# Unrolled first stage, earlier state update in the hyperbolic projection, and batch totals from an eighth tile

## What was changed

The class Front goes; its work for the first stage is written out there, without loops on the engines, with three buffers of x instead of two, with the row copies of batch b and the statistics of batch b+1 interleaved on VectorE, and with the root of batch b+1 taken on ScalarE at the end of batch b. In the hyperbolic projection results() is split into take() and results(), update() into a part of three tiles ahead of results(b) and a part of four behind it, now for batch b+2, and the root of the next variance is taken before the squares. In routing the buffer of choices has an eighth tile of zeros, so the running sums over tiles give the batch's total as an eighth column group, and the seven matmuls for the total go.

```diff
+        DEEP = 3
+        x = sb("gp_x", [P, DEEP, T, D])
+        stats = sb("gp_stats", [P, T, 6])
+        mv = sb("gp_mv", [P, 2, T, 2])
+        sd = sb("gp_sd", [P, T])
+        rstd = sb("gp_rstd", [P, 2, T])
+        shift = sb("gp_shift", [P, 2, T])
+        xn = sb("gp_xn", [P, T, D])
+        xt = sb("gp_xt", [P, T, D])
+        x_loaded = [sem(f"gp_x_loaded{q}") for q in range(DEEP)]
+        stats_made, mv_made, sd_made, rstd_made, shift_made, xn_made, turned, xt_made = (sem(s) for s in (
+            "gp_stats_made", "gp_mv_made", "gp_sd_made", "gp_rstd_made", "gp_shift_made", "gp_xn_made", "gp_turned", "gp_xt_made"))
...
-                def work(b, pair, p, more):
-
-                    f.scales(dve, nc, b, p)
-                    if more:
-                        f.moments(dve, nc, b + 1, pair + p, 1 - p)
-                    dve.wait_ge(rows_stored[p], 16 * pair + 16)
+                def stats_of(b, lo, hi):
+
+                    dve.wait_ge(x_loaded[b % DEEP], 16 * (b // DEEP + 1))
+                    if b:
+                        dve.wait_ge(mv_made, b)
+                    for i in range(lo, hi):
+                        op = v.bn_stats(stats[:, i, :], x[:, b % DEEP, i, :])
+                    if hi == T:
+                        op.then_inc(stats_made, 1)
+
+                def moments(b):
+
+                    dve.wait_ge(stats_made, b + 1)
                     for i in range(T):
-                        dve.wait_ge(projected, 1 + b * T + i + 1)
-                        v.tensor_copy(rows[:, p, i, :], c.bank[2 + i % 2][:, 0:A_ROW])
-                        op = v.tensor_copy(c.dst_score[:, bass.ds((b * T + i) * HEADS, HEADS)], c.bank[2 + i % 2][:, A_ROW:A_ROW + HEADS])
-                        op.then_inc(rows_copied, 1)
+                        op = v.bn_aggr(mv[:, b % 2, i, :], stats[:, i, :])
+                    op.then_inc(mv_made, 1)
+
+                def scales(b):
+
+                    dve.wait_ge(sd_made, b + 1)
+                    v.reciprocal(rstd[:, b % 2, :], sd[:, :]).then_inc(rstd_made, 1)
+                    dve.wait_ge(rstd_made, b + 1)
+                    v.scalar_tensor_tensor(shift[:, b % 2, :], mv[:, b % 2, :, 0], -1.0, rstd[:, b % 2, :], ALU.mult, ALU.mult).then_inc(shift_made, 1)
+
+                def work(b):
+
+                    if b >= 2:
+                        dve.wait_ge(rows_stored[b % 2], 16 * (b // 2))
+                    for i in range(T):
+                        dve.wait_ge(projected, b * T + i + 1)
+                        v.tensor_copy(rows[:, b % 2, i, :], c.bank[2 + i % 2][:, 0:A_ROW])
+                        n = b * T + i
+                        v.tensor_copy(c.dst_score[:, n * HEADS:(n + 1) * HEADS], c.bank[2 + i % 2][:, A_ROW:A_ROW + HEADS]).then_inc(rows_copied, 1)
+                        if b + 1 < NB:
+                            if i < 4:
+                                stats_of(b + 1, 2 * i, min(2 * i + 2, T))
+                            if i == 4:
+                                moments(b + 1)
+                            if i == 5:
+                                scales(b + 1)
...
+                def deviation(b):
+
+                    act.wait_ge(mv_made, b + 1)
+                    nc.scalar.activation(sd[:, :], mv[:, b % 2, :, 1], ACT.Sqrt, bias=c.eps[:, 0:1]).then_inc(sd_made, 1)
+
+                deviation(0)
+                for b in range(NB):
+                    act.wait_ge(shift_made, b + 1)
+                    for i in range(T + 1):
+                        if i < T:
+                            if b:
+                                act.wait_ge(turned, (b - 1) * T + i + 1)
+                            nc.scalar.activation(xn[:, i, :], x[:, b % DEEP, i, :], ACT.Identity,
+                                                 bias=shift[:, b % 2, i:i + 1], scale=rstd[:, b % 2, i:i + 1]).then_inc(xn_made, 1)
+                        if i >= 1:
+                            if b:
+                                act.wait_ge(projected, (b - 1) * T + i)
+                            act.wait_ge(turned, b * T + i)
+                            nc.scalar.copy(xt[:, i - 1, :], c.bank[(i - 1) % 2][:, 0:D]).then_inc(xt_made, 1)
+                    if b + 1 < NB:
+                        deviation(b + 1)
...
+                for b in range(NB - 2):
+                    if b + DEEP < NB:
+                        sp.wait_ge(xn_made, (b + 1) * T)
+                        load(b + DEEP)
+                    store(b)
...
-                def update(b):
+                def update(b, lo, hi):
 
                     dve.wait_ge(x_biased, b + 1)
-                    for i in range(T):
+                    for i in range(lo, hi):
                         dve.wait_ge(mixed, b * T + i + 1)
                         now = x[:, b % DEEP, i, :]
                         v.tensor_tensor(now, now, c.bank[4 + i % 4][:, 0:D], ALU.add).then_inc(x_mixed, 1)
+
+                def moments(b):
...
-                def results(b):
+                def take(b):
 
                     for i in range(T):
                         dve.wait_ge(projected, b * T + i + 1)
@@ -1659,6 +1621,9 @@
                         v.tensor_copy(said[:, i, :], c.bank[2 + i % 2][:, D:D + 3]).then_inc(raw_made, 1)
                     dve.wait_ge(raw_made, (b + 1) * T)
                     v.tensor_tensor(biased[:, :, :], said[:, :, :], att_bias[:, :].rearrange("p (o r) -> p o r", o=1).broadcast_to([P, T, 3]), ALU.add).then_inc(biases_added, 1)
+
+                def results(b):
...
-                update(0)
+                AHEAD = 3
+                update(0, 0, T)
+                moments(0)
+                scales(0)
+                update(1, 0, T)
+                moments(1)
                 for b in range(NB):
-                    scales(b)
+                    take(b)
                     if b + 1 < NB:
-                        update(b + 1)
+                        scales(b + 1)
+                    if b + 2 < NB:
+                        update(b + 2, 0, AHEAD)
                     results(b)
+                    if b + 2 < NB:
+                        update(b + 2, AHEAD, T)
+                        moments(b + 2)
...
+                    if b + 1 < NB:
+                        root_variance(b + 1)
                     for i in range(T):
                         act.wait_ge(raw_made, b * T + i + 1)
                         nc.scalar.activation(act_junk[:, :], raw[:, i, :], ACT.Square, accum_out=square[:, i:i + 1]).then_inc(squared, 1)
@@ -1718,8 +1695,6 @@
                     act.wait_ge(biases_added, b + 1)
                     nc.scalar.activation(ez[:, :], biased[:, :, 0], ACT.Exp, scale=-1.0).then_inc(ez_made, 1)
                     nc.scalar.activation(norm[:, :], square[:, :], ACT.Sqrt).then_inc(norm_made, 1)
-                    if b + 1 < NB:
-                        root_variance(b + 1)
...
-                    v.tensor_tensor(base[:, 1 - b % 2, :], base[:, b % 2, :], c.bank[4][:, P:P + REGIONS], ALU.add)
+                    v.tensor_tensor(base[:, 1 - b % 2, :], base[:, b % 2, :], c.bank[4][:, T * REGIONS:(T + 1) * REGIONS], ALU.add)
...
+                v.memset(chosen[:, T, :, :], 0.0)
...
-                    t.matmul(c.bank[4][:, 0:T * REGIONS], before[:, :], chosen[:, :, :, :].rearrange("p t k e -> p (t k e)"), start=True, stop=False, skip_group_check=True)
+                    t.matmul(c.bank[4][:, 0:(T + 1) * REGIONS], before[:, :], chosen[:, :, :, :].rearrange("p t k e -> p (t k e)"), start=True, stop=False, skip_group_check=True)
                     for i in range(T):
                         tokens = chosen[:, i:i + 1, :, :].rearrange("p t k e -> p t (k e)")
-                        if i < T - 1:
-                            t.matmul(c.bank[4][:, (i + 1) * REGIONS:T * REGIONS].rearrange("p (t r) -> p t r", r=REGIONS), c.ones[:, :], tokens.broadcast_to([P, T - 1 - i, REGIONS]),
-                                     start=False, stop=(i == T - 2), skip_group_check=True)
-                    for i in range(T):
-                        op = t.matmul(c.bank[4][:, P:P + REGIONS], c.ones[:, :], chosen[:, i, :, :].rearrange("p k e -> p (k e)"), start=(i == 0), stop=(i == T - 1), skip_group_check=True)
+                        op = t.matmul(c.bank[4][:, (i + 1) * REGIONS:(T + 1) * REGIONS].rearrange("p (t r) -> p t r", r=REGIONS), c.ones[:, :], tokens.broadcast_to([P, T - i, REGIONS]),
+                                      start=False, stop=(i == T - 1), skip_group_check=True)
                     op.then_inc(counted, 1)
```

More of the change, by code:

```diff
@@ L239, in schedule_and_project @@
         rows_stored = [rows_stored0, rows_stored1]
-        f = Front(nc, ctx, "gp")
+        DEEP = 3
[10 more added lines that the diff above has]
+            "gp_stats_made", "gp_mv_made", "gp_sd_made", "gp_rstd_made", "gp_shift_made", "gp_xn_made", "gp_turned", "gp_xt_made"))
         dst_in = sb("dst_in", [P, KC, P], I32)
@@ L289, in _, with load @@
             def _(sp):
```

(77 more changed lines are left out.)

## The computation

```python
def reference(x, src, dst, ...):                   # x: 12500 x 256, 200,000 edges
    h = _layernorm(x)
    # layer 0, graph: h @ W to 4 heads of 32, a_src/a_dst scores, softmax over each node's edges
    x = x + gat(h, src, dst)
    # layer 0, slices: slice softmax weights (8 heads x 64), pooled tokens, attention, spread back
    x = x + slice_attention(_layernorm(x))
    # layer 1, graph
    h_raw = _layernorm(x) @ W.T + b
    h = h_raw / norm(h_raw) * sigmoid(_layernorm(x) @ mag_w.T + mag_b) * 1.5
    agg = edge_softmax_sum(h[src], scores)
    x = x + clip_to_ball(tanh(norm(h + agg)) * (h + agg) / norm(h + agg))
    # layer 1, experts: top 2 of 8 by gate logits, softmax of the two
    t = _layernorm(x)
    x = x + sum_over_top2(share * (relu(t @ W1[e] + b1[e]) @ W2[e] + b2[e]))
    return x
```

## Baseline

| what | before |
|---|---|
| median of the runs | 6862.9 us |
| profiled execution: time, span | 6870.39 us, 6868.6 us |
| first stage, first to last normalise | 25.2 to 190.0 us |
| hyperbolic projection, first to last raw row | 3137.6 to 3455.1 us |
| routing, first to last choice of experts | 5679.8 to 5940.4 us |
| granted TensorE clock at 100-180, 3200-3400, 5700-5900 us | 0.88, 0.98, 0.50 |
| DMA share in these windows | 0.50, 0.58, 0.77 |
| TensorE busy in these windows | 52.37 of 80, 170.83 of 200, 140.70 of 200 us |
| VectorE busy in these windows | 40.70 of 80, 109.45 of 200, 141.38 of 200 us |

### One profiled run, no edit

One profiled execution on the slowest core, in us unless ns is written; L12 is line 12 of the kernel. 1 busy time (PEld: TensorE's weight loads), 2 busy tenths in 40 slices (PEclk: granted clock), 3 DMA queues, 4 the chain that ended last, 5 costly groups with the idle time before them and its releaser, 6 DMA issues. The chain is left out here.

```text
span 6868.6 us, 104091 instructions
## 1 busy us (share of the span) xinstructions
PE 4862.3 (71%) x22643; PEld 3582.3 (52%) x22644; DVE 4359.8 (63%) x15679; ACT 2370.7 (35%) x5002; POOL 3892.1 (57%) x3787
## 2 busy tenths in 40 slices
PE   5577777777777549978846666666666647489998
PEld 5355555555555436746724333433333436488888
DVE  5576667767776667854556666666666667444444
ACT  4333333333333214524533332333233336322222
POOL 0677777777777420001157777777777735534444
PEclk8555555555555579979967777777777775599999
DMA  4322222222222252215534344333333448444444
GB/s 116 85 58 58 59 58 58 58 58 59 58 58 58 64 155 89 97 59 187 173 94 107 106 107 107 106 106 106 107 106 106 106 117 252 149 69 68 68 68 62
DMA packets 470542, 649.16 MB, mean 95 GB/s; under 512 B 116180, under 2 KB 355477, under 8 KB 470069
## 3 DMA queue, kind: packets, MB, share of 16 engines
q0 software_dynamic: 173680, 387.99, 24.2%
q1 hardware_dynamic: 296493, 257.73, 12.4%
HBM read 497.63 MB, written 147.77 MB: 94 GB/s over the span
## 5 line engine op out<-in xcount | busy, mean ns | idle before, releaser
L696 POOL DMA_INDIRECT ea_rows<-a_table,ea_src_now x1664 | 1609.7, 967 | 652.9 <-issue 463.5
L696 POOL DMA_INDIRECT eb_rows<-b_table,eb_src_now x1664 | 1605.8, 965 | 564.5 <-issue 473.4
L943 PE MATMUL bank<-ea_msg,ea_hot 128*128 128x136 f32 x3328 | 1135.8, 497 | 85.9 <-DVE ea_msg L820 83.7
L943 PE MATMUL bank<-eb_rows,eb_hot 128*128 128x257 f32 x3328 | 1069.0, 458 | 83.0 <-DVE eb_hot L824 82.1
L943 PEld LDWEIGHTS bank<-ea_msg,ea_hot 128*128 128x128 f32 x3328 | 880.6, 329 | 206.8 <-issue 104.0
L842 DVE TENSOR_TENSOR b_sums<-b_sums,bank 128x257 f32 x1664 | 704.1, 423 | 234.6 <-PE bank L943 198.7
L842 DVE TENSOR_TENSOR a_sums<-a_sums,bank 128x136 f32 x1664 | 490.8, 295 | 391.3 <-PE bank L943 346.5
L943 PEld LDWEIGHTS bank<-eb_rows,eb_hot 128*128 128x128 f32 x3328 | 584.5, 213 | 270.1 <-issue 111.5
L2254 POOL DMA_INDIRECT out<-ex_y,ex_token x212 | 351.0, 1655 | 521.2 <-DVE ex_y L2348 505.3
L824 DVE TENSOR_SCALAR eb_hot<-ramp_row,eb_place,eb_weight 128x128 f32<-128x128 f32 x1664 | 568.1, 364 | 22.7 <-ACT eb_weight L866 22.7
L853 ACT ACTIVATE eb_away<-bank,minus_ramp 128x512 f32<-128x512 f32 x416 | 285.9, 687 | 705.4 <-PE bank L890 705.4
(11 more groups left out here) (500 smaller groups left out, 8184.2 us busy)
## 6 DMA issues: line engine op xcount, KB each, us to landing
ex_xs<-routed SPq DMA_DIRECT2D x212, 129.5 KB, 2.0
ea_rows<-a_table,ea_src_now POOLq DMA_INDIRECT x1664
eb_rows<-b_table,eb_src_now POOLq DMA_INDIRECT x1664
swt<-st_swt SPq DMA_DIRECT2D x14, 1792.0 KB
hp_swt<-swt SPq DMA_DIRECT2D x14, 1792.0 KB
b_table<-hp_rows SPq DMA_DIRECT2D x14, 903.0 KB
fr_h<-b_table SPq DMA_DIRECT2D x14, 903.0 KB
x_gp<-x SPq DMA_DIRECT2D x14, 896.0 KB, 5.2
```

Source lines behind the costliest of these rows:

```text
L696: nc.gpsimd.indirect_dma_start(rows[:, p, s, :], None, table, bass.IndirectOffsetOnAxis(ap=src_now[:, p, s:s + 1], axis=0)).then_inc(gathe ...
L943: nc.tensor.matmul(ring[k % Q][:, 0:width], hot[:, k // Q % 2, k % Q, :], rhs, start=True, stop=True).then_inc(summed, 1)
```

## Timing with the edit

Change in run time: -1.3%.

After the change one launch takes 6775.19 us (median of four runs, 6770.15 to 6777.56), before it 6864.01 us in the same runs: a ratio of 0.9873, 95% interval 0.9858 to 0.9888, 89 us less. The profiled executions span 6773.8 us after and 6868.6 us before, 94.8 us apart; the profiled execution before took 6870.4 us, 6 us over the median, which is why the cuts add up to more than the 89 us. The table cuts both at the same instructions.

A forecast was written before the change was run, and what follows sets the result against it. Three successive stages were taken as bound by loops across engines in each batch, not by an engine's work; savings of 25, 17 and 28 us sum to 70, from 6862.9 to 6793 us, range 6768 to 6822.

The forecast's parts named there:

- three terms: Savings in first stage, hyperbolic projection and routing, 25, 17 and 28 us, added because the stages run one after another.
- The rival: Projection and routing DMA-held, no gain; first stage's interleaved statistics stall TensorE, adding 20 us, for 6883; slower given 0.02.
- First stage, forecast 25 us: First stage: ScalarE sets the pace at 9.3 us; eight late batches save 20 us, six early ones about 5.
- Hyperbolic projection, forecast 17 us: Hyperbolic projection: three tiles taken ahead remove TensorE's 2.84 us stop in the mixing; 1.3 us a batch, 17 us.
- the loop through the load: Hyperbolic projection: rows, their store, then the next load before mixing allow no less than about 22.8 us a batch.
- Routing, forecast 28 us: Routing: replacing the 14 count passes saves 2.6 us a batch, 2.0 after scatter and DMA queues keep part; 28 us.

## Afterwards

### Why the prediction was right, and where it was off

The forecast was 70 us less, 6793 us with a range of 6768 to 6822; the kernel took 6775.2, 89 us less. Direction and range held, and so did the addition of three stages that follow each other; one of three terms was badly sized. The rival, that statistics between the row copies would stall TensorE, did not come: in the late batches VectorE waited 2.2 us a batch for TensorE's results, and no wait of TensorE for VectorE's copies is left.

**Main cause.** The gain is three separate pieces: 38.3 us in the first stage, 28.7 in routing, 20.4 in the hyperbolic projection, read at the same instructions in both traces. With the first stage alone changed the kernel took 6817.4 us against 6863.4, with routing alone changed 6832.6; the projection's change was not run alone, and its share is read from its stretch. The largest piece, the first stage, is two mechanisms. In the eight late batches (store to store 10.9 us before, 7.4 after) it is the load of x that no longer holds VectorE, and TensorE behind it: with two buffers and the statistics in one block it came back, 10.3 us a batch and the stage 31.0 us longer; with either one of the two alone the batches stayed at 7.3 to 7.5 us. Over all eight that kernel had 10.2 us a batch, so some 0.7 us of the 3.5 are not the load's; they go with the straight code. In the six batches that share VectorE with the schedule it is the interleaving of the statistics of one batch with the row copies of the one before: with all statistics in one block again and three buffers kept, the sixth store came at 106.3 us, as before (105.6), instead of 91.8.

**First stage, forecast 25 us, measured 38.3: the mis-sized term.** Its mechanism held, for ScalarE does set the pace of a late batch: seven pairs of normalise and copy in 6.2 us, then the root and the hand-over to VectorE and back in 1.3, with 1.5 forecast. Three sizes failed. A late batch was put at 9.3 us after the change, from a rhythm of 1.1 us for a pair; that is the rhythm of the hyperbolic projection, and this stage's own rows before had 0.75 us (normalises at 129.42, 130.18 and 130.93). A late batch takes 7.46. It was put at 11.84 us before, from one pair of batches; the mean of the eight is 10.9. And the six early batches were given 5 us where they gave 13.8. The 27.8 us of the late batches and these 13.8 make 41.6, of which 3.2 are lost at the end of the stage, where the stores are crowded and the next stage's first gather waits for them.

**What each piece of the first stage does.** The forecast gave three buffers, interleaving and straight code together one credit. They aren't additive: a third buffer alone is worth nothing (6774.4 us without it against 6775.2), because with two buffers the interleaved statistics begin 5.3 us after their load was issued (119.19 to 124.50), just as it lands. The straight code and the root taken ahead are worth about 7 us, the 7.4 by which the first gather still precedes that of the kernel before when both others are undone. ScalarE's table loads of 1.28 us, six between the batches before and none after, add up to 7.7 us and would account for it; they weren't tried by themselves. The Trainium skill, in "ScalarE activation tables: per-element evaluation and per-set limits", section "Table sets in the compiler and the runtime", says that the back end places the table loads per block; the trace agrees, with a load in every second batch in the loop over pairs and none between batches in straight code.

**Part of the gain went with TensorE's clock.** This was no term of the forecast. With two buffers and the block, so with the load wait in place, TensorE stood some 2 us in each batch, the granted clock then fell to 0.73 in the 5.3 us that follow (a part of them at 1.2 GHz, the rest at 2.4), and four projection passes took 1.11 us instead of 0.70. In the kernel before it was 0.87 from the store of batch 5 on (105.6 to 183.9 us); in the kernel after it is 1.00 from 100 to 145 us. A wait of VectorE of 1.6 us thus went with a batch 3.0 us longer. That the clock makes up the rest is read from the rows; no run held it apart from the wait.

**Hyperbolic projection, forecast 17 us, measured 20.4.** The stop of 2.84 us in the middle of the mixing went, as forecast, and the mixing now waits for its load in each batch, 1.2 us on average; batches are 23.0 us apart where the loop through the load was to allow no less than 22.8 (24.35 before). That floor isn't a hard one: in three more kernels with the same projection they were 22.5 to 22.8 us apart. The forecast also passed over two waits of VectorE for ScalarE's exponential and square root, 3.4 us a batch in the kernel before (3200 to 3400 us) and nearly gone after (1.2 us in all from 3160 to 3360):

```profile
DVE hp_ez L1663 <- ACT hp_ez L1719: 17.8, 8, 3.2
...
DVE hp_norm L1666 <- ACT hp_norm L1720: 9.8, 8, 1.5
```

How much of the gain is due to the stop and how much to these waits stays open. The 3 us more come from the last two batches, which have no load behind them and went from 23.8 and 20.0 us to 20.0 and 17.2. With the loads issued ahead of the rows, the wait for them went, but the stage became 10 us longer; by its rows GpSimd's 4 us bias add then fell on VectorE's row scaling or the small products beside it.

**Routing, forecast 28 us, measured 28.7.** The 14 passes for the batch's totals went, with the totals now an eighth column group of the running sums, VectorE's wait for the counts fell from 3.3 to 0.8 us, and batches are 17.5 us apart instead of 20.05 (first to last choice, 227.2 against 260.6 us by thirteen): 33 us. The scatter on GpSimd was expected to hold back some 0.6 us in each batch. It held nothing back between the batches, and did so at the end: its last start came 33.1 us after the last choice of experts before, and 38.0 after, so 4.9 us returned. The 28 us thus came out nearly right with the loss in another place.

### What to carry to other kernels

Measure the rhythm of a stage in its own rows and over all of its batches, not in one pair and not in a stage that looks alike. Where a wait can be hidden by a buffer more or by using the data later, one of the two can be enough, as in the first stage here; try the one that costs no memory first, and look at the stretches in which the engine has no gap, where the order of its work counts by itself. Before a load is pulled forward, see which work on another engine it releases and what that will run against.

### What the runs showed of the hardware

An elementwise add on GpSimd over 128x1792 f32 held up some of VectorE's work on SBUF by about its own length. Beside the add (4.12 us) seven row scalings took 5.65 us instead of 1.93, and an add over 128x21 took 3.96 us where it takes 0.18 with no GpSimd work beside it. VectorE's adds with one input from PSUM weren't held up: `hp_raw<-bank,hp_b_row` took 0.42 us beside the GpSimd add and without it, 34 times in the kernel before. The Trainium skill, "SBUF — State Buffer", section "Who interferes with whom", says that a VectorE instruction in a two-port mode, which it lists as open to `tensor_scalar`, or one with two SBUF inputs beside a GpSimd instruction that reads SBUF, shares a port pair with GpSimd, that whoever issues first has it for the whole instruction while the other fully blocks, and that VectorE with at most one SBUF input outside those modes isn't affected. The rows agree: the 3.7 us by which the scalings grew and the 3.8 us of the small add are about one GpSimd add each, and the adds that read PSUM kept their 0.42 us.

The end of the first stage gave 3.2 us back. Busy tenths of the DMA engines in 40 equal slices, and the stores of rows with their median time to landing, of the kernel before from 180 to 200 us and of the kernel after from 140 to 162 us:

```profile
DMA  9999999999999799900000000003997000002211
...
a_table<-rows SPq DMA_DIRECT2D x2, 462.0 KB, 4.5
```

```profile
DMA  8999999999878799999998999997210000001111
...
a_table<-rows SPq DMA_DIRECT2D x2, 462.0 KB, 7.7
```

Before, the engines had run empty at 189 us, 4 us ahead of the last store of rows at 192.9, which landed 3.3 us later (196.2), and the gather followed the store by 7.0 us. After, the schedule's stores and those of the rows are closer together, the engines are busy until about 155 us, 4 us past the issue of the last store at 151.3; it landed 6.6 us after its issue (157.9), and the gather follows the issue by 10.2 us. In both kernels the next stage's first load is issued 1.1 us behind that landing.
